# Layer 1's expert stage: down products from 16-bit halves, two experts behind up and gate, with a shorter routing chain

### Which function is being tuned?

```python
def _L1_ffn_ref(x, w1s, w2s, w3s, W1, W2, W3, Wg):        # 128 -> 512 -> 128, 8 experts
    def geglu(x, w1, w2, w3):
        return jax.nn.gelu(x @ w1, approximate=False) * (x @ w2) @ w3
    xf = x.reshape(-1, C)
    shared = geglu(xf, w1s, w2s, w3s)
    idx = jnp.argmax(xf @ Wg, axis=-1)
    final = jnp.zeros_like(xf)
    for e in range(N_EXPERTS):
        y = geglu(xf, W1[e], W2[e], W3[e])
        final = final + jnp.where((idx == e)[:, None], y, 0.0)
    return (shared + final).reshape(B, T, C)
...
x = x + _L1_ffn_ref(_layernorm(x), ...)                    # last of the four blocks; all is float32
```

### What was edited?

Down products of all experts but the last are made from halves: four columns by three 16-bit matmuls. For that `gated` writes the product of gate and gelu back over the gate bank in PSUM, ScalarE copies it out as fp16 (`copy_out`), and VectorE subtracts that copy from the PSUM value for the fp16 rest (`low`). The gate bank is free only after `low`, so the gate product of expert e waits for `low_done` where it waited for `hidden_done`. Down of expert e - 2 follows up and gate of expert e, and `add` moves with it. GpSimd also splits the down weights, eight splits ahead of the stage (four before) and nine in it (five before). The routing reads the logits from PSUM and has four operations where it had six, with the copy counted. The last expert keeps the float32 down product.

```diff
--- before.py
+++ after.py
@@ -54,7 +54,9 @@
 
 LAST_SPREAD_AT = 3
 
-EARLY_GATES = 4
+
+EARLY_SPLITS = [("gate", 0), ("gate", 1), ("gate", 2), ("gate", 3), ("down", 0), ("down", 1), ("down", 2), ("down", 3)]
+LATE_SPLITS = [("gate", 4), ("down", 4), ("gate", 5), ("down", 5), ("gate", 6), ("down", 6), ("gate", 7), ("down", 7), ("gate", 8)]
 
 WARM_LN3 = 34
 AUG = D + 1
@@ -961,8 +963,10 @@
                     pool.wait_ge(experts.up.loaded, 16)
                 experts.up.rest(nc.gpsimd, UP_RESTS.index(t)).then_inc(experts.up_rests, 1)
         pool.wait_ge(experts.gate.loaded, 16)
-        for e in range(EARLY_GATES):
-            experts.gate.rest(nc.gpsimd, e).then_inc(experts.gate_rests, 1)
+        for i, (what, e) in enumerate(EARLY_SPLITS):
+            if (what, e) == ("down", 0):
+                pool.wait_ge(experts.down.loaded, 16)
+            experts.split(nc.gpsimd, what, e)
 
     def on_vector(dve):
         row_link = Chain(dve, row_chain)
@@ -1143,16 +1147,25 @@
     def __init__(self, nc, ctx, src, ops, up):
         self.src, self.up = src, up
         self.gate = SplitWeights(nc, ctx, "gate1", src, ops.region[:, 0:E1 * FF])
-        self.down = ops.region[:, E1 * FF:2 * E1 * FF]
+        self.down = SplitWeights(nc, ctx, "down1", src, ops.region[:, E1 * FF:2 * E1 * FF])
         self.router = ctx.enter_context(nc.sbuf_tensor("wg1", [P, E], FP32))[:]
-        self.loaded, self.up_rests, self.gate_rests = (ctx.enter_context(nc.semaphore(n)) for n in ("experts_loaded", "up1_rests", "gate1_rests"))
+        self.loaded, self.up_rests, self.gate_rests, self.down_rests = (
+            ctx.enter_context(nc.semaphore(n)) for n in ("router1_loaded", "up1_rests", "gate1_rests", "down1_rests"))
 
     def load(self, sp):
         self.gate.load(sp)
-        for tile, name in ((self.down, "down1"), (self.router, "wg1")):
-            sp.dma_start(tile, self.src[name]).then_inc(self.loaded, 16)
+        self.down.load(sp)
+        sp.dma_start(self.router, self.src["wg1"]).then_inc(self.loaded, 16)
         sp.wait_ge(self.gate.loaded, 16)
-        sp.wait_ge(self.loaded, 32)
+        sp.wait_ge(self.down.loaded, 16)
+        sp.wait_ge(self.loaded, 16)
+
+    def split(self, gpsimd, what, e):
+
+        if what == "gate":
+            self.gate.rest(gpsimd, e).then_inc(self.gate_rests, 1)
+        else:
+            self.down.rest(gpsimd, e).then_inc(self.down_rests, 1)
 
 
 def layer1_experts(nc, ctx, psum, attention_added, x, ident, eps, ones16, rank8, ops, experts, out_d):
@@ -1165,13 +1178,16 @@
 
     free = lambda i: ops.query[:, (PAIRS - 3 + i) * TOK:(PAIRS - 2 + i) * TOK]
     x_h, x_l = (free(2).bitcast(FP16)[:, i * TOK:(i + 1) * TOK] for i in range(2))
-    xT3, logits, peak, value, gates = free(0), sb("logits1", [P, E]), sb("peak1", [P, 1]), sb("value1", [P, E]), sb("gates1", [P, E1])
-    gelu, hidden = (ops.ring[:, i * 2 * FF:(i + 1) * 2 * FF].rearrange("p (n f) -> p n f", f=FF) for i in range(2))
-    up_ps, gate_ps, down_ps, (router_ps, turn_ps) = psum.banks
-    dve_chain, logits_done = sem("e1_dve_chain"), sem("logits1_done")
+    xT3, peak, gates = free(0), sb("peak1", [P, 1]), sb("gates1", [P, E1])
+    gelu, hidden = ops.ring[:, 0:2 * FF].rearrange("p (n f) -> p n f", f=FF), ops.ring[:, 2 * FF:3 * FF]
+    hidden_h, hidden_l = (ops.ring[:, i * FF:(i + 1) * FF].bitcast(FP16).rearrange("p (n f) -> p n f", f=FF) for i in (4, 5))
+    up_ps, gate_ps, down_ps, last_ps = psum.banks
+    router_ps, turn_ps, value = last_ps[0], last_ps[1], last_ps[0][:, 256:256 + E]
+    dve_chain, logits_done, routed = sem("e1_dve_chain"), sem("logits1_done"), sem("routed1")
     high_ready, low_ready = sem("xT3_high_ready"), sem("xT3_low_ready")
     up_done, gate_done, gelu_done, hidden_done, down_done, added, stored = (
         sem(n) for n in ("up1_done", "gate1_done", "gelu1_done", "hidden1_done", "down1_done", "added1", "stored"))
+    hidden_out, low_done = sem("hidden1_out"), sem("hidden1_low")
     ln3 = LayerNorm(nc, ctx, "ln3", x, ident, eps, turn_ps[:, 0:TOK], xT3, free(1))
 
     def on_tensor(pe):
@@ -1180,7 +1196,7 @@
         pe.wait_ge(high_ready, 1)
 
         def up_and_gate(e):
-            for bank, weights, left, done in ((up_ps, experts.up, gelu_done, up_done), (gate_ps, experts.gate, hidden_done, gate_done)):
+            for bank, weights, left, done in ((up_ps, experts.up, gelu_done, up_done), (gate_ps, experts.gate, low_done, gate_done)):
                 if e >= 2:
                     pe.wait_ge(left, e - 1)
                 if weights is experts.gate:
@@ -1196,38 +1212,61 @@
                 last.then_inc(done, 1)
 
         def down(e):
-            pe.wait_ge(hidden_done, e + 1)
             if e >= 2:
                 pe.wait_ge(added, e - 1)
-            for f in range(FC):
-                w = slice((e * FC + f) * D, (e * FC + f + 1) * D)
-                last = nc.tensor.matmul(down_ps[e % 2][:, 0:D], hidden[:, e % 2, f * TOK:(f + 1) * TOK], experts.down[:, w],
-                                        start=f == 0, stop=f == FC - 1)
+            out = down_ps[e % 2][:, 0:D]
+            rows = lambda tile, f: tile[:, e % 2, f * TOK:(f + 1) * TOK]
+            cols = lambda f: slice((e * FC + f) * D, (e * FC + f + 1) * D)
+            if e == E1 - 1:
+                pe.wait_ge(hidden_done, E1)
+                for f in range(FC):
+                    last = nc.tensor.matmul(out, hidden[:, f * TOK:(f + 1) * TOK], experts.down.whole[:, cols(f)], start=f == 0, stop=f == FC - 1)
+            else:
+                pe.wait_ge(experts.down_rests, e + 1)
+                pe.wait_ge(hidden_out, e + 1)
+                for f in range(FC):
+                    nc.tensor.matmul(out, rows(hidden_h, f), experts.down.high[:, cols(f)], start=f == 0, stop=False)
+                    nc.tensor.matmul(out, rows(hidden_h, f), experts.down.low[:, cols(f)], start=False, stop=False)
+                pe.wait_ge(low_done, e + 1)
+                for f in range(FC):
+                    last = nc.tensor.matmul(out, rows(hidden_l, f), experts.down.high[:, cols(f)], start=False, stop=f == FC - 1)
             last.then_inc(down_done, 1)
 
         pe.wait_ge(experts.up_rests, E1)
         up_and_gate(0)
-        pe.wait_ge(experts.loaded, 32)
+        pe.wait_ge(experts.loaded, 16)
         pe.wait_ge(ln3.ready, 1)
         nc.tensor.matmul(router_ps[:, 0:E], xT3[:], experts.router, start=True, stop=True).then_inc(logits_done, 1)
-        for e in range(1, E1):
+        up_and_gate(1)
+        for e in range(2, E1):
             up_and_gate(e)
-            down(e - 1)
+            down(e - 2)
+        down(E1 - 2)
+        pe.wait_ge(experts.down.loaded, 16)
         down(E1 - 1)
 
+
     def on_scalar(act):
+        def copy_out(e):
+            act.wait_ge(hidden_done, e + 1)
+            if e >= 2:
+                act.wait_ge(down_done, e - 1)
+            nc.scalar.activation(hidden_h[:, e % 2, :], gate_ps[e % 2][:], ACT.Copy).then_inc(hidden_out, 1)
+
         ln3.scalar(act)
         for e in range(E1):
             act.wait_ge(up_done, e + 1)
             if e >= 2:
                 act.wait_ge(hidden_done, e - 1)
             nc.scalar.activation(gelu[:, e % 2, :], up_ps[e % 2][:], ACT.Gelu).then_inc(gelu_done, 1)
+            if e:
+                copy_out(e - 1)
 
     def on_gpsimd(pool):
 
         pool.wait_ge(ln3.ready, 1)
-        for e in range(EARLY_GATES, E1):
-            experts.gate.rest(nc.gpsimd, e).then_inc(experts.gate_rests, 1)
+        for what, e in LATE_SPLITS:
+            experts.split(nc.gpsimd, what, e)
 
     def on_vector(dve):
         link = Chain(dve, dve_chain)
@@ -1237,9 +1276,23 @@
         def gated(e):
             dve.wait_ge(gelu_done, e + 1)
             dve.wait_ge(gate_done, e + 1)
+            out = hidden if e == E1 - 1 else gate_ps[e % 2][:]
+            nc.vector.tensor_tensor(out, gate_ps[e % 2][:], gelu[:, e % 2, :], ALU.mult).then_inc(hidden_done, 1)
+
+        def low(e):
+            dve.wait_ge(hidden_out, e + 1)
             if e >= 2:
                 dve.wait_ge(down_done, e - 1)
-            nc.vector.tensor_tensor(hidden[:, e % 2, :], gate_ps[e % 2][:], gelu[:, e % 2, :], ALU.mult).then_inc(hidden_done, 1)
+            nc.vector.tensor_tensor(hidden_l[:, e % 2, :], gate_ps[e % 2][:], hidden_h[:, e % 2, :], ALU.subtract).then_inc(low_done, 1)
+
+        def route():
+
+            logits = router_ps[:, 0:E]
+            dve.wait_ge(logits_done, 1)
+            link(nc.vector.reduce_max(peak[:], logits, AX))
+            link(nc.vector.scalar_tensor_tensor(out=value, in0=logits, scalar=peak[:], in1=rank8[:], op0=ALU.is_equal, op1=ALU.mult))
+            link(nc.vector.reduce_max(peak[:], value, AX))
+            nc.vector.tensor_scalar(gates[:, 1:E1], value, peak[:], None, ALU.is_equal).then_inc(routed, 1)
 
         def add(e):
             dve.wait_ge(down_done, e + 1)
@@ -1250,13 +1303,17 @@
 
         link(nc.vector.memset(gates[:, 0:1], 1.0))
```

(16 more changed lines are left out.)

### What does the profiler show before the change?

How to read it: one execution, slowest core, us unless ns; L and a number is a source line. 1 busy time by engine, 2 the same in 40 slices (tenths; PEclk the granted TensorE clock), 3 DMA queues, 4 the chain that set the end, 5 groups by cost and what they waited for, 6 DMA issues and landing times.

```text
span 373.5 us, 10598 instructions; the slowest of 8 cores (371.0 to 373.5 us)
## 1 busy us (share of the span) xinstructions
PE 353.6 (95%) x4541; PEld 331.6 (89%) x4541; DVE 298.9 (80%) x415; ACT 260.0 (70%) x353; POOL 242.8 (65%) x160
## 2 busy tenths in 40 slices
PE   2999999989999999999999999999999999958997
PEld 1989899879999899989999999999999999958897
DVE  4742489889999898989898989998898889961643
ACT  3575689688788777877776878777777866880321
POOL 3545597068677677878787778667766768983500
PEclk9999999999999999999999999999999999979999
DMA  7999704300000000000000000000000019300000
GB/s 193 300 328 333 270 2 136 118 3 2 2 2 3 2 2 2 2 3 0 2 2 2 3 2 2 2 3 2 2 2 2 2 51 348 115 0 2 2 2 9
DMA packets 5296, 21.04 MB, mean 56 GB/s; under 512 B 873, under 2 KB 1282, under 8 KB 4866
## 3 DMA queue, kind: packets, MB, share of 16 engines
q1 hardware_dynamic: 5250, 20.37, 16.8%
HBM read 20.30 MB, written 0.07 MB: 55 GB/s over the span
## 4 chain that ended last, share of the span: by engine, by line
PE 77%; DVE 10%; ACT 4%; DMA 3%; issue 2%; SPq 2%; DVEq 0%; ACTq 0%
PE psum L737 11%; PE psum L741 11%; PE psum L738 11%; PE psum L763 10%; PE psum L765 10%; PE psum L764 10%; DVE score_ring L1052 5%; DMA score_ring<-in_up 3%; PE psum L1204 2%; PE psum L509 2%; PE psum L496 2%; ACT score_ring L855 1%; DVE running_max L1010 1%; PE psum L131 1%; PE psum L791 1%
## 5 line engine op out<-in xcount | busy, mean ns | idle before, releaser
L953 POOL TENSOR_TENSOR score_ring<-score_ring 128x1024 f16<-128x1024 f32 (+1 forms) x100 | 186.1, 1865 | 77.8 <-ACT score_ring L865 77.5
L763 PE MATMUL psum<-ctx_h,score_ring 128*128 128x129 f16 x816 | 145.0, 222 | 0.4 <-POOL score_ring L953 0.3
L765 PE MATMUL psum<-ctx_h,score_ring 128*128 128x129 f16 x816 | 145.0, 221 | 0.0
L764 PE MATMUL psum<-ctx_l,score_ring 128*128 128x128 f16 x816 | 144.9, 220 | 0.0
L1052 DVE TENSOR_TENSOR score_ring<-score_ring,psum 128x1024 f32<-128x1024 f32 (+1 forms) x104 | 123.0, 1190 | 0.5 <-PE psum L779 0.5
L855 ACT ACTIVATE score_ring<-psum 128x1024 f32<-128x1024 f32 (+1 forms) x91 | 91.7, 1007 | 42.7 <-issue 27.2
L865 ACT ACTIVATE score_ring<-score_ring 128x1024 f32<-128x1024 f32 (+1 forms) x104 | 107.4, 1037 | 15.3 <-DVE score_ring L1052 14.2
L737 PE MATMUL psum<-region 128*128 128x256 f16 x408 | 111.3, 273 | 1.6 <-DVE running_max L1010 1.3
L741 PE MATMUL psum<-region 128*128 128x256 f16 x408 | 111.2, 273 | 0.2 <-DVE region L980 0.2
L738 PE MATMUL psum<-region 128*128 128x256 f16 x408 | 111.2, 273 | 0.0
L1010 DVE TENSOR_TENSOR running_max<-psum,running_max 128x1024 f32<-128x1024 f32 x77 | 94.1, 1222 | 19.7 <-ACT score_ring L855 16.4
(11 more groups left out here) (170 smaller groups left out, 365.0 us busy)
## 6 DMA issues: line engine op xcount, KB each, us to landing
ctx_raw<-in_up SPq DMA_DIRECT2D x1, 2304.0 KB, 9.0
region<-in_gate SPq DMA_DIRECT2D x1, 2304.0 KB, 9.8
region<-in_down SPq DMA_DIRECT2D x1, 2304.0 KB, 15.8
score_ring<-in_ctxT SPq DMA_DIRECT2D x5, 448.0 KB, 6.9
score_ring<-in_up SPq DMA_DIRECT2D x4, 512.0 KB, 15.3
score_ring<-in_down SPq DMA_DIRECT2D x4, 512.0 KB, 16.4
ctx_raw<-in_ctx_tiles SPq DMA_DIRECT2D x5, 384.0 KB, 17.5
ctx_raw<-in_ctx_tiles SPq DMA_DIRECT2D x3, 448.0 KB, 17.7
```

Of the source, the lines that this page charges most:

```text
L763: nc.tensor.matmul(out, high(t)[:, p], ops.ctx_h[:, tile, 0:AUG], start=begin, stop=False, skip_group_check=True)
L764: nc.tensor.matmul(out[:, 0:D], high(t)[:, p], ops.ctx_l[:, tile, :], start=False, stop=False, skip_group_check=True)
L765: last = nc.tensor.matmul(out, low(t)[:, p], ops.ctx_h[:, tile, 0:AUG], start=False, stop=end, skip_group_check=True)
L953: nc.gpsimd.tensor_tensor(low(t)[:, 0:w], slot(t)[:, 0:w], high(t)[:, 0:w], ALU.subtract).then_inc(rest_done, 1)
```

### What were the times without the change?

| | before |
|---|---|
| time, median of 3 runs | 376.07 us |
| span of the profiled execution, slowest core | 373.5 us |
| spans of the 8 cores | 371.0 to 373.5 us |
| PE busy | 353.6 us, 95% |
| DVE busy | 298.9 us, 80% |
| ACT busy | 260.0 us, 70% |
| POOL busy | 242.8 us, 65% |
| granted TensorE clock from 338 us to the end | 1.00 |

### What did the forecast say?

The prediction took a loop through gate product, `gated`, `add` and `low` as the bound: 2.54 us a turn, five such turns, then the tail, ending 1.2 us later than before. It gave 377.3 us, range 375.8 to 378.8 us.

### What happened to the run time?

The kernel needs nearly the same time, 0.38% more.

The changed kernel takes 377.43 us (median of 8 runs, 375.34 to 377.96) against 375.89 us for the kernel before beside it (8 runs, 375.05 to 377.33): a ratio of 1.0038, 95% interval [1.0021, 1.0054], so about 1.4 us slower. The profiled execution took 376.94 us as a whole and spans 375.1 us.

A forecast was written before the change was run, and what follows sets the result against it.

The forecast's parts named there:

- the growth of the stage: Expert stage: the last down and its `add` start at 372.3 us against 371.04 us, 1.2 us longer.
- TensorE's work: Expert stage: down from halves cuts it from 2.29 to 2.01 us an expert, alone worth 2.2 us over eight experts.
- The loop: Expert stage: gate product, `gated`, `add`, `low`, next gate product take 2.54 us, 0.25 us more than before.
- the way to the other side: `low` of half the length: loop near 2.2 us, time about 375.0 us; chance of a faster kernel 0.13.
- The routing: Start of the expert stage: the short routing brings `gated(1)` from 354.32 us to about 352.0 us.
- The end: `low(7)` ends at 370.9 us, down 7's last third takes 0.22 us, last down and `add` start 1.15 us later.
- The gate product of expert 2: Early expert stage: `low(0)` ends near 353.3 us and this product starts at 353.4 us.
- GpSimd's extra splits: Down weights: the added splits run where GpSimd idles or ahead of their use; no time was given for them.

### Why was the prediction right?

The prediction said 377.3 us, 1.2 us slower than 376.07 us. Measured were 377.43 us against 375.89 us and a ratio of 1.0038 [1.0021, 1.0054], about 1.4 us slower. The expert stage, counted on each core from the fp16 cast that opens it to the start of its last `add`, grew from 22.70 us to 24.20 us, 1.5 us. That the whole time fits within 0.1 us is partly luck: the growth of the stage was forecast 0.25 us too small, and the kernel before came out 0.18 us faster beside the changed one than in the three runs that the forecast started from.

**The main cause** is a new loop: gate product, `gated`, `add`, `low`, next gate product. With two gate banks that are held until `low` has read them, five of the seven turns from `gated(1)` to `gated(8)` take 2.55 us, where TensorE's work had set a pace of 2.29 us. Two runs show it without changing the amount of work. With `low` ahead of `add` in VectorE's order the turn fell to 2.30 us. With a third gate bank it fell to 2.03 us, the stage to 20.3 us and the kernel to 373.53 us, ratio to before 0.9954 [0.9930, 0.9977]; so holding two banks costs the changed kernel 3.9 us of its stage. Adding 0.22 us of matmuls to TensorE in each of seven turns left the stage at 24.20 us, so what the halves save on TensorE is not what the time hangs on.

**TensorE's work was foreseen to fall from 2.29 us to 2.01 us an expert.** It did: with three gate banks the turn is 2.03 us. The difference is in down from halves, 0.70 us long and not 0.67 us. Nothing of what is saved reaches the end of the changed kernel, as TensorE waits for `low` six times, 2.5 us in all.

**The loop was put at 2.54 us,** as a sum of distances between the starts of operations. Measured: 2.55 us. Using start distances and not lengths is what made it fit: the lengths of `gated` and `add`, 0.70 us and 0.34 us, would have given 0.17 us too much in every turn. `low` was taken to be as long as `gated`, 0.69 us; it measured 0.68 us. So the way to the other side that was named, a `low` of half the length through its fp16 operands, did not come about: reading 512 float32 columns from PSUM with an fp16 operand and an fp16 result took as long as with float32.

**The routing was foreseen to bring `gated(1)` 2.3 us forward.** It came 2.28 us sooner. The four operations take 0.9 us where six took 3.2 us. The short routing alone, on the kernel before, brings it 2.25 us forward but is worth only 1.05 us of the stage, and gives 374.37 us, ratio 0.9964 [0.9945, 0.9982]. The rest was slack there, since TensorE waited for that `gated` only once. In the changed kernel there is no such slack: with the six operations put back into it the stage was 26.4 us on six of the eight cores, 2.2 us longer.

The three old operations with both inputs in SBUF took 0.75 to 0.96 us for 8 columns while GpSimd was splitting weights, and those that replace them 0.23 us under the same splits. The operations are not slow as such. The same helper does layer 0's routing, at a time when GpSimd runs no split, and there the same operation with both inputs in SBUF is short, in the same trace of the kernel before. VectorE's timeline, layer 0 and then layer 1:

```profile
23.96 0.17 DVE L178 TENSOR_TENSOR region<-region,rank 128x8 f32<-128x8 f32 x1
```

```profile
352.33 0.96 DVE L178 TENSOR_TENSOR value<-gates,rank 128x8 f32<-128x8 f32 x1
```

GpSimd ran one operation of 8 columns at the first, and its stream of 512-column splits, 1.0 us each, at the second. The Trainium skill, "SBUF — State Buffer", section "Who interferes with whom", says that a VectorE instruction with two SBUF inputs contends with a GpSimd instruction that reads SBUF, and that one with at most one SBUF input, outside certain fast modes, does not. The lengths agree with it; no run took the splits away from layer 1, so the contention is read from these rows.

**The end was foreseen as well, and is a cost of its own.** The float32 down product of the last expert stands behind the one of expert 7, whose last third waits for `low(7)`, and that stands in VectorE's order behind `gated(8)` and `add(5)`. From `gated(8)` to the last `add` it is 3.07 us instead of 1.94 us. Held against the kernel with the short routing alone (stage 21.65 us), the rest of the change costs 2.55 us: 1.44 us in the turns from `gated(1)` to `gated(8)` (17.41 us against 15.97 us) and 1.13 us in this tail, less 0.03 us at `gated(1)`. The tail is still there with the third gate bank, and that kernel is faster all the same, as its turns take 13.52 us.

**What was too small** is small. The gate product of expert 2 started where it was foreseen, but `low(7)` ended 22.66 us into the stage and not 22.57 us, as the turns were 0.01 to 0.03 us longer each. From there to the last `add` it took 1.53 us and not 1.37 us: 0.06 us from the end of `low(7)` back to TensorE, and 0.07 us before the float32 product starts, were not in the sum. Together that is the 0.25 us by which the stage grew more than foreseen.

**GpSimd's extra splits cost nothing visible.** They were expected where GpSimd idles or ahead of their use. The eight early splits were done 6.1 us before GpSimd had anything else to do. In the stage nine splits ran from 349.38 to 358.41 us without a pause, TensorE waited for none of them, and `gated` and `low` had the same length under them and behind them.

### What carries over to other kernels?

Before an operation is made cheaper on the engine that sets the pace, write down who gives each PSUM bank back, and add up that loop by start distances. If it is longer than the engine's new work, the saving is lost. Here a third bank was worth 3.9 us of the stage and an earlier release in VectorE's order 0.9 to 1.3 us, while the cheaper operation gave nothing as long as that loop stood. When an operation is moved out of one loop, look for what waits on it elsewhere: the exchanged `add` took 0.4 us back at the end, in a turn where nothing hid it. For a change of 0.4% in a kernel whose slowest core varies by 2 us, measure the stage on every core between two fixed operations; here the eight cores agreed to 0.03 us wherever the clock stayed the same.

### What did the runs show of the hardware?

The same wait can bring TensorE's clock down on one core and leave it on another. With the old routing in the changed kernel TensorE waited 3.05 us on every core; the granted clock fell from 1.00 (2.4 GHz) to 0.50 (1.2 GHz) in that wait on two cores and not on the other six. It stayed there some 6 us after work had begun again and cost those cores 2.15 us. No wait of the changed kernel's expert stage was over 0.8 us, and its clock there stayed at 1.00 to the last `add` on all eight cores. The Trainium skill, "TensorE: Matmul & The Clock Gate", section "What's actually happening", says that the gate drops the array to 1.2 GHz when it has been idle and frees it to 2.4 GHz with sustained work; the drop in that wait and the later return agree. Why six cores kept their clock through the same wait stays open here.

The same happens in the attention, ahead of the change, and it goes with the spread of the whole times. Busy time by stretch in the changed kernel (columns: stretch, its length, busy us of PE, PEld, DVE, ACT and POOL with instructions, granted clock, DMA share, GB/s), core 5 (slowest, 375.1 us), then core 0 (373.1 us):

```profile
334.00:336.00 2.00, 2.00 (x21) 1.95 (x19) 0.35 (x2) 1.22 (x2) 2.00 (x2) 0.50 0.00 0
```

```profile
334.00:336.00 2.00, 2.00 (x39) 2.00 (x37) 0.48 (x2) 1.47 (x2) 1.96 (x2) 1.00 0.00 0
```

On both, TensorE had little to do from 328 to 330 us (busy 0.42 and 0.16 us of 2 us), and the clock fell: on core 0 in that stretch, on core 5 in the next. Core 0 was back at 1.00 by 334 us, core 5 only after 336 us. Core 5 reached the expert stage 2.0 us later (348.49 against 346.48 us) and then needed the same 24.2 us for it. Cores 6 and 7 have the late fall too and span 375.0 us, and cores 2 to 4, whose clock stayed at 1.00 there, span 373.1 to 373.3 us.
